# Projecting the next batch's keys inside the score rounds of this one

**Trace summary.** The page is one execution under the profiler, slowest core; times in us unless marked ns, Lnnn a source line. Parts: engine busy times, 40 slices in busy tenths (PEclk is TensorE's granted clock), DMA queues, the critical chain, the costliest instruction groups (busy, mean ns, idle before and its releaser), DMA issues.

```text
span 661.6 us, 15329 instructions
## 1 busy us (share of the span) xinstructions
PE 562.5 (85%) x5429; PEld 407.6 (62%) x5429; DVE 332.0 (50%) x736; ACT 297.6 (45%) x578; POOL 174.3 (26%) x241
## 2 busy tenths in 40 slices
PE   2977899889989998998999899899988455499997
PEld 2654577567757766776776677578567324256665
DVE  2645554656556465655636555553661655322221
ACT  2412565546556554655655465565535121022222
POOL 2223313512431350243135024313620100401111
PEclk9966999999999999998999999999989575589999
DMA  8688636835962682586278259607820810268882
GB/s 227 136 229 215 148 89 180 217 67 173 223 149 84 187 217 57 173 223 149 89 187 218 50 173 223 149 0 188 221 54 1 261 57 0 82 215 293 292 293 81
DMA packets 67446, 103.77 MB, mean 157 GB/s; under 512 B 7616, under 2 KB 46257, under 8 KB 67424
## 3 DMA queue, kind: packets, MB, share of 16 engines
q1 hardware_dynamic: 53312, 88.79, 50.4%
q10 hardware_dynamic: 13296, 13.12, 7.1%
q0 software_dynamic: 816, 1.58, 0.7%
HBM read 77.86 MB, written 25.59 MB: 156 GB/s over the span
## 4 chain that ended last, share of the span: by engine, by line
PE 35%; DMA 19%; issue 15%; SPq 13%; DVE 8%; POOL 8%; ACT 3%; POOLq 0%; DVEq 0%; ACTq 0%
SPq L1054 10%; PE bank L1378 8%; DMA kst<-k_parts 8%; DMA k_parts<-kp 7%; POOL kp L1109 7%; PE bank L726 5%; PE bank L745 4%; PE bank L1362 4%; PE bank L1291 3%; PE bank L1333 3%; PE bank L1273 2%; SPq L1045 2%; DMA x_sb<-in_x 1%; DVE cxT_part L1472 1%; DVE res L1483 1%
## 5 line engine op out<-in xcount | busy, mean ns | idle before, releaser
L1496 DVE TENSOR_REDUCE mx<-bank 128x1 f32<-128x512 f32 x192 | 121.7, 686 | 83.3 <-PE bank L1333 83.0
L1198 ACT ACTIVATE prob<-bank 128x512 f32<-128x512 f32 (+1 forms) x208 | 115.1, 594 | 92.3 <-PE bank L1362 91.0
L1378 PE MATMUL bank<-prob,vaug 128*34 128x128 f32 (+1 forms) x1664 | 111.0, 278 | 0.0
L1109 POOL TENSOR_TENSOR kp<-res,kp 128x512 bf16<-128x512 f32 x64 | 59.3, 927 | 173.9 <-DVE kp L1490 172.7
L1378 PEld LDWEIGHTS bank<-prob,vaug 128*34 128x34 f32 (+1 forms) x1664 | 88.8, 113 | 15.8 <-issue 9.4
L1291 PE MATMUL bank<-cxT_part,wk_part 128*128 128x512 f32 (+1 forms) x384 | 94.2, 384 | 2.9 <-DVE res L1483 2.9
L1207 ACT ACTIVATE res<-bank 128x512 f32<-128x512 f32 (+1 forms) x104 | 61.3, 597 | 64.0 <-PE bank L1307 45.4
L1125 POOL TENSOR_TENSOR vaug<-res 128x256 f32<-128x256 f32 (+1 forms) x104 | 74.3, 728 | 53.4 <-ACT res L1207 53.4
L1304 PE MATMUL bank<-wkv_parts,cxT_part 128*128 128x512 f32 (+1 forms) x208 | 83.5, 431 | 2.0 <-DVE qtok L1552 2.0
L1483 DVE SCALAR_TENSOR_TENSOR res<-bank,bkc,kp 128x512 f32<-128x512 f32 x64 | 40.5, 632 | 86.0 <-ACT kp L1183 85.9
L1333 PE MATMUL bank<-kst,qb 96*64 96x512 bf16 (+1 forms) x512 | 65.5, 355 | 20.0 <-DMA kst<-k_parts 19.6
(11 more groups left out here) (183 smaller groups left out, 530.5 us busy)
## 6 DMA issues: line engine op xcount, KB each, us to landing
kst<-k_parts SPq DMA_DIRECT2D x192, 200.1 KB, 5.3
w_sb<-in_L_ffn_W SPq DMA_DIRECT2D x18, 1024.0 KB, 5.9
cx<-in_ctx ACTq DMA_DIRECT2D x24, 512.0 KB, 4.1
k_parts<-kp SPq DMA_DIRECT2D x48, 256.0 KB, 4.3
k_parts<-kp SPq DMA_DIRECT2D x48, 144.2 KB, 4.8
qst<-q_parts SPq DMA_DIRECT2D x6, 256.0 KB, 5.1
a_slots<-empty SPq DMA_DIRECT2D x1, 1419.0 KB, 12.0
x_slots<-empty SPq DMA_DIRECT2D x1, 1408.0 KB, 6.1
```

The costliest lines, as they stand in the source:

```text
L1109: pool.tensor_tensor(kp[2][:, g, c * CH * P:c * CH * P + w], res[:, k % RR, 0:w], kp[1][:, g, c * CH * P:c * CH * P + w], ALU.subtract).th ...
L1198: act.activation(prob[0:rows_, n % RP, :], bkS[n % 2][0:rows_, :], ACT.Exp).then_inc(s_exp, 1)
L1378: mm = pe.matmul(bkO[r:r + 2 * VW, (jj // 2) * P:(jj // 2 + 1) * P], vaug[0:keys(t), t, 2 * jj:2 * jj + 2, :].rearrange("p h v -> p (h v)" ...
L1496: dve.tensor_reduce(mx[:, g * NPJ + j, c:c + 1], bkX(n)[:, :], AX.X, ALU.max).then_inc(s_mx, 1)
```

**Old kernel.**

| | before |
|---|---|
| time, median of 3 | 664.0 us |
| profiled execution | 663.73 us, span 661.6 us |
| mean granted TensorE clock | 0.929 |
| TensorE busy | 562.5 us, 85% |
| VectorE busy | 332.0 us, 50% |
| ScalarE busy | 297.6 us, 45% |
| GpSimd busy | 174.3 us, 26% |
| one batch in the loop | 57.6 us |
| a key unit of 512 keys | TensorE 1.66 us, ScalarE 0.69, VectorE 0.75 and 0.43, GpSimd 1.09 |
| a pair of transposes, of scores, of maxima, of value products on TensorE | 1.32, 0.57, 0.56, 0.88 us |
| the values stage of one batch | 231.59 to 247.07 us |

**Task.**

```python
# x (8, 64, 256): 8 batches of 64 queries.  ctx (8, 1601, 256).  16 heads of 16.
Qp = layernorm(x) @ Wq + bq
Kp = ctx @ Wk + bk                      # 1601 keys of each batch
Vp = Kp @ Wv + bv                       # values from the projected keys
scores = einsum('bhqd,bhkd->bhqk', Qh, Kh) / sqrt(16)
Oh = Qh + einsum('bhqk,bhkd->bhqd', softmax(scores), Vh)
x = x + layernorm(O + gelu(O @ Wo + bo))          # O = layernorm(Oh)
x = x + causal_attention(layernorm(x))            # one head, width 16
x = x + ffn_top1_of_8_experts(layernorm(x))
```

**Patch.**

`between_batches` is gone. `first_half` now holds the transposes (`t+`) and key units 0 to 4 (`k+`) of batch i+1 among the score rounds of batch i; `second_half` holds key units 5 to 7. In the values stage the maxima's units come one value unit later, and `m` at its end instead of three units earlier. The second half's maxima use two banks instead of three, key units 0 to 4 all use bank 2 (three banks in turn before), and units 5, 6 and 7 banks 3, 4 and 2. The last batch has a body of its own, without a successor's units. Waits, the third parts on GpSimd and the copy of the queries move with the units. The same arithmetic is done on the same tiles.

```diff
@@ -98,10 +98,13 @@
         bkV = [bank[2], bank[1]]
         def bkX(n):
 
-            return [bank[3], bank[4], bank[5], bank[6]][n % 4] if n < UG else [bank[3], bank[4], bank[2]][(n - UG) % 3]
+            return [bank[3], bank[4], bank[5], bank[6]][n % 4] if n < UG else [bank[3], bank[4]][(n - UG) % 2]
 
         bkS = [bank[5], bank[6]]
-        bkK = [bank[3], bank[4], bank[2]]
+        def bkK(n, first):
+
+            return [bank[3], bank[4], bank[2]][n % 3] if first else bank[{NC + 1: 3, NC + 2: 4}.get(n, 2)]
+
         bkH = [bank[2], bank[3], bank[6], bank[7]]
         bkO = bank[7]
 
@@ -939,52 +942,54 @@
             order, w = [("v", 0), ("o", 0)], 0
             for t in range(1, KT):
                 order.append(("v", t))
-                if t % 2:
-                    while w < min(UG, 4 + (t - 1) // 2 * 3):
+                if t > 1 and t % 2 == 0:
+                    while w < min(UG, 4 + (t - 2) // 2 * 3):
                         order.append(("b", w))
                         w += 1
                 if t == KT - 4:
                     order.append(("p", 0))
-                if t == KT - 3:
-                    order.append(("m", 0))
             assert w == UG
+            return order + [("m", 0)]
+
+        def rounds(g, n):
+
+            return ([("s", g * UG + m) for m in range(n, min(UG, n + 2))],
+                    [("a", g * UG + m) for m in range(max(0, n - 2), min(UG, n))])
+
+        def first_half(last):
+
+
+            order = [] if last else [("t+", 0)]
+            for n in range(0, UG + 2, 2):
+                scores, values = rounds(0, n)
+                step, maxima = n // 2, [("b", UG + w) for w in range(n, min(UG, n + 2))]
+                if not last:
+                    order += [("t+", t) for t in ((1,) if step == 0 else (2 * step, 2 * step + 1)) if t < NTR]
+                order += scores
+                if not last and 0 < step <= NC:
+                    order.append(("k+", step - 1))
+                order += maxima
+                if ("b", UB - 1) in maxima:
+                    order.append(("p", 1))
+                if n >= UG and not last:
+                    order.append(("k+", NC))
+                order += values
+            return order + [("m", 1)]
+
+        def second_half(beside):
+
+
+            order, keys_ = [], list(range(NC + 1, NKP)) if beside else []
+            for n in range(0, UG + 2, 2):
+                scores, values = rounds(1, n)
+                if n != 2:
+                    order += [("k", k) for k in keys_[:1]]
+                    keys_ = keys_[1:]
+                order += scores + values
             return order
 
-        def score_order(g, beside):
-
-            order, w = [], 0
-            for n in range(0, UG + 2, 2):
-                order += [("s", g * UG + m) for m in range(n, min(UG, n + 2))]
-                while beside and w < min(UG, n + 3):
-                    order.append(("b", UG + w))
-                    w += 1
-                    if w == UG:
-                        order.append(("p", 1))
-                order += [("a", g * UG + m) for m in range(max(0, n - 2), min(UG, n))]
-            return order + ([("m", 1)] if beside else [])
-
-        EARLY = 4
-
-        def between_batches():
-
-            keys_, scores = proj_order(), score_order(1, False)
-            order = keys_[:KD]
-            keys_ = keys_[KD:]
-
-            early = keys_.index(("k", NC - 1)) + 1
-            for n, unit_ in enumerate(keys_):
-                if n < early:
-                    order += scores[n * EARLY // early:(n + 1) * EARLY // early]
-                elif unit_ != ("k", NKP - 1):
-                    at = EARLY + 4 * (n - early)
-                    order += scores[at:at + 4]
-                else:
-                    order += scores[EARLY + 4 * (n - early):]
-                order.append(unit_)
-            return order
-
-        def batch_order(first):
-            return ([] if first else between_batches()) + value_order() + score_order(0, True)
+        def batch_order(first, last=False):
+            return ([] if first else second_half(True)) + value_order() + first_half(last)
 
 
         FIRST_ORDER = proj_order()
@@ -992,7 +997,7 @@
             FIRST_ORDER.insert(FIRST_ORDER.index(unit_) + 1, (step, 0))
 
         TAIL_ORDER = []
-        for kind, n in score_order(1, False):
+        for kind, n in second_half(False):
             TAIL_ORDER.append((kind, n))
             if kind == "s" and n - UG in CHAIN_EARLY:
                 TAIL_ORDER.append(("chain", CHAIN_EARLY[n - UG]))
...
@@ -1095,20 +1101,20 @@
             def batch_queries(i):
                 pool.tensor_copy(qb[:, :, :], qst[0:QR, :, bass.ds(i * SQ, SQ)]).then_inc(s_qb, 1)
 
-            def body(i, first):
-                if not first:
-                    pool.wait_ge(s_ms, i * UB)
-                    batch_queries(i)
-                for k in range(NKP):
+            def third_parts(b, units, first):
+                for k in units:
                     g, c = divmod(k, NC)
-                    pool.wait_ge(s_k2, i * NKP + k + 1)
+                    pool.wait_ge(s_k2, b * NKP + k + 1)
                     if not first and c == 0:
-                        pool.wait_ge(l_kw[g], i * 96)
+                        pool.wait_ge(l_kw[g], b * 96)
                     w = width(c)
 
                     pool.tensor_tensor(kp[2][:, g, c * CH * P:c * CH * P + w], res[:, k % RR, 0:w],
                                        kp[1][:, g, c * CH * P:c * CH * P + w], ALU.subtract).then_inc(s_k3, 1)
+
+            def body(i, first, last):
                 if first:
+                    third_parts(0, range(NKP), True)
                     pool.wait_ge(l_qst, 96)
                     pool.wait_ge(s_k3, NKP)
                     batch_queries(0)
@@ -1126,6 +1134,11 @@
                                        res[0:r, t % RR, 0:D].rearrange("p (h d) -> p h d", d=DH),
                                        res[0:r, t % RR, D:2 * D].rearrange("p (h d) -> p h d", d=DH),
                                        ALU.add).then_inc(s_vev, 1)
+                if not last:
+                    third_parts(i + 1, range(NC), False)
+                    pool.wait_ge(s_ms, (i + 1) * UB)
+                    batch_queries(i + 1)
+                    third_parts(i + 1, range(NC, NC + 1), False)
 
             over_batches(ET.Pool, body)
             tail_pool(pool)
...
@@ -1257,38 +1272,45 @@
                                 mm = pe.matmul(bk_[:, :], wq_sb[:, k, m * P:(m + 1) * P], xnT[:, k, :],
                                                start=(k == 0), stop=(k == KD - 1))
                             mm.then_inc(s_qps, 1)
-                    if kind == "t":
+                    b = i + 1 if kind in ("t+", "k+") else i
+                    if kind in ("t", "t+"):
                         c, kt = divmod(n, KD)
                         if kt == 0:
-                            pe.wait_ge(l_ctx[c], i * 16 + 16)
+                            pe.wait_ge(l_ctx[c], b * 16 + 16)
                         if n >= 2:
-                            pe.wait_ge(s_ctxT[kt], i * NC + c)
-                        elif not first:
+                            pe.wait_ge(s_ctxT[kt], b * NC + c)
+                        elif kind == "t+":
 
                             if n == 0:
-                                pe.wait_ge(s_vcp, i * NV)
+                                pe.wait_ge(s_vcp, b * NV - 1)
                             else:
-                                pe.wait_ge(s_mrow, 2 * i)
+                                pe.wait_ge(s_mrow, 2 * b - 1)
                         for t in range(c * CH, min(KT, (c + 1) * CH)):
                             mm = pe.transpose(bkT[n % 2][:, (t % CH) * P:(t % CH) * P + keys(t)],
                                               cx[0:keys(t), t, kt * P:(kt + 1) * P],
                                               ident[0:keys(t), 0:keys(t)])
                         mm.then_inc(s_tr, 1)
-                    elif kind == "k":
+                    elif kind in ("k", "k+"):
                         g, c = divmod(n, NC)
+                        early = kind == "k" and first
                         if not g:
                             for k in range(KD):
-                                pe.wait_ge(s_ctxT[k], i * NC + c + 1)
-                        if n >= 3:
-                            pe.wait_ge(s_res, i * NKP + n - 2)
-                        elif n == 2 and not first:
-                            pe.wait_ge(s_vcp, i * NV)
-                        elif not first:
-                            pe.wait_ge(s_mx, i * UB)
+                                pe.wait_ge(s_ctxT[k], b * NC + c + 1)
+                        if early:
+                            if n >= 3:
+                                pe.wait_ge(s_res, n - 2)
+                        elif n == 0:
+                            pe.wait_ge(s_vcp, b * NV)
```

(79 more changed lines are left out.)

**Forecast.** TensorE was taken to bound the batch loop, leaving only 4.47 us of idle time per period to win. Waits of 4.0 less 1.2 us charged gave 2.8 us, times seven periods 20 us: 644 us, range 636 to 656.

**Outcome.** Faster: a run takes 3.9% less time than it did.

The changed kernel takes 636.53 us in the median (635.24 to 638.32, four runs) against 662.88 us before (660.7 to 666.15). The ratio is 0.9605, 95% interval 0.9564 to 0.9646: 26 us less. The profiled execution's span is 633.5 us (before 661.6), its mean granted TensorE clock 0.938 (0.929).

What follows compares the result with a forecast made beforehand.

Steps and rivals of the forecast that it cites:

- 1.1 us at the transposes: Steady period: TensorE's 1.1 us wait between the transposes and VectorE's subtractions goes, as transposes no longer wait for their own subtraction.
- 0.8 us at the maxima's turn: Values stage: TensorE's 0.8 us wait goes, as the turn moves to the stage's end, four value units after its chain.
- the stacking that starts some 7 us sooner relative to the values: Group 1's keys, done about 8 us into the second half, are stacked sooner, so the 2.1 us DMA wait should go.
- the saving of a steady period: Batch loop: 4.0 us of waits less 1.2 us of charges, net 2.8 us per period, times seven periods: 20 us.
- the listed waits: TensorE's waits in a steady period: 4.0 of 4.47 us idle time, as 2.1, 1.1 and 0.8 us, all to go.
- the turn with one free transpose: End of the values stage: 0.4 us expected back where the maxima's turn is followed by only one free transpose.
- the output's turn: 0.5 us expected back where this turn follows the last values with one unit between.
- maxima in two banks: 0.3 us expected back from maxima held to two banks.
- The strongest way to slower: Key rounds: TensorE waits 1 us for maxima in five rounds, seven batches lose 35 us: about 679 us; slower chance 0.05.

**Why the prediction was right, and where its sum was short.**

The prediction was 644 us with a range of 636 to 656, and the kernel takes 636.5: a gain of 26 us where 20 were forecast. The range held by half a microsecond, and two of the four executions (635.2 and 636.0 us) lie under it, so its lower edge held with luck.

**What bounds the kernel.** The prediction said that TensorE sets the pace of the batch loop and that only its 4.5 us of idle time per batch can be won. It held: TensorE's busy time per batch stayed (53.1 and 52.9 us), its idle time fell to 1.6 us, and the period went from 57.55 to 54.51 us. The forecast was 2.8 us a steady period, 3.04 came.

**The main cause.** TensorE no longer waits for the DMAs that stack the second head group's keys. Over eight batches it waited 19.6 us for stacked keys, 15.9 for the second group's and 3.7 for the first group's in batches 0 and 1; after the change it waits 0.3 us in all. The kernel before with only two of the second group's twelve DMAs in each looped batch, which takes that wait away and leaves the others, ran in 643.6 against 663.1 us, 68% of the whole gain by the ratios. The period fell to 55.08 us, within 0.6 us of the changed kernel's. What else the change removed in a period, 1.1 us at the transposes and 0.8 us at the maxima's turn, less the 1.4 us of small waits that it added, comes to 0.5 us and fits the 0.6 that are left; these parts were not measured one by one in the changed kernel.

**Why the keys are in time.** The prediction put it down to the stacking that starts some 7 us sooner relative to the values. It does start 7.4 us sooner, 1.2 us behind their start instead of 8.6 (which the prediction read as 10), but that is only half the reason. With the stacking held back to its old place the changed kernel kept a period of 54.63 us and lost only 4 us, all but 0.1 in the last batch by the traces. In the other batches the first reader of these keys now stands behind two transposes, and the rounds up to the first reader of the second six DMAs are stretched by transposes and key units. There the earlier start is a reserve, and it is needed only in the last batch, which has no such work. Without it there is next to no room: with the stacking another 2.4 us later each batch waited 2.2 to 3.0 us, the period was 58.89 us and the kernel slower (666.9 us) than before the change.

**The step that was short: where the sum was taken.** The prediction multiplied the saving of a steady period by seven and took the rest as untouched. Three terms were missing. The last batch's value and first score stages have the same waits and no period behind them: they gave 4.1 us. Batches 0 and 1 also waited for the first group's keys, 3.7 us. And the clock was priced at nothing. In the kernel before, the granted clock fell to 0.50 for about 3 us in batch 0 and in the last batch after key waits of 1.6 and 1.9 us, and once more in a middle batch; after the change the steady periods all read 1.00. TensorE's busy time over the whole kernel fell by 6.0 us (562.5 to 556.5) for the same 5,429 matmuls, part of it the falls and part the transposes, which now come in pairs (two in a row take 1.09 us, one alone 0.66; 36.1 to 32.1 us in all by the profile). The first period gave 4.6 us and the second 4.0 where 2.8 were counted for each. The Trainium skill, "TensorE: Matmul & The Clock Gate", section "HAM oscillation — how this bites in real kernels", describes a kernel whose waits for DMA send the array to its lower clock, so that the matmuls behind each wait start slow. The trace agrees in kind, though not for every wait: a wait of 2.28 us in the last batch of the held-back kernel was followed by value products at 1.92 instead of 1.04 us.

**What a listed wait is worth.** The prediction added up the listed waits. The wait at the maxima's turn (6.2 us in all) was worth nothing when it alone was taken out: with the turn one value unit later in the kernel before, the time was 662.7 us, ratio 0.9996. Of the 0.77 us that the wait took in a batch, 0.64 came back right behind it, in the next pair of scores, which waited 0.18 us for the turned maxima and took 0.46 us longer. TensorE reached the keys hardly sooner, and the clock fell more often, so that its busy time rose by 8.3 us. Whether an earlier arrival at keys that are still on their way would have bought anything was not measured. The sum came out near the truth in the steady period (2.8 against 3.04 us) because the change removed the key wait with the others and brought only 1.4 us of new ones.

**What was charged against it.** The prediction set 0.4 us for the turn with one free transpose, 0.5 at the output's turn, 0.3 for maxima in two banks. Measured: 0.22, 0.41 and 0.19. It left out the border of the halves, where two key units stand with only one value product and the second turn of the maxima between them, and a pair of scores behind them waits 0.59 us for ScalarE's exp. Together 1.4 us against 1.2.

**The strongest way to slower did not come.** It said that VectorE's 3.9 us of work in a key round, in order, would hold back maxima in two banks by 1 us in five rounds of each batch. There is one such wait a batch and it is 0.19 us: between the maxima of one round and those of the next stand transposes, scores and a key unit, so VectorE has the time (such a round takes TensorE 4.4 us by the trace; the prediction put it at 5.2).

**What to carry to other kernels.**

List the waits in the order in which one batch meets them, and take the large ones out one at a time, by a kernel that leaves out only their cause: here the wait for one group's keys alone was worth about 70% of the gain, and another listed wait, moved away alone, was worth nothing. Look at what stands right behind a unit that is moved, as that is where its wait can come back. A wait for a DMA can be hidden by starting its cause sooner or by putting work of the next batch in front of its first reader, and the last batch, which has no such work, needs the first. Count stages, not periods (eight value stages have seven periods between them), and add to each TensorE wait of about 2 us what the granted clock shows behind it.

**What the runs showed of the hardware that was not expected.**

The clock fell after short waits: in the kernel before it read 0.50 from 486 to 489 us, 1.4 us behind a wait of 1.9 us. It does not fall after each such wait (the kernel before waited 1.46 us in one steady period at a clock of 1.00 throughout), and in the kernel with only the turn moved it stood at 0.50 for some 6 us behind a wait of 0.82 us. With the second group's key waits gone it never fell in the steady periods, in two different kernels (the changed one, and the one before with ten of these DMAs left out). In the kernel whose stacking came latest the slower matmuls behind each wait cost about 1.9 us beside a wait of 2.4. What decides whether a given wait is followed by a fall was not found.
